# Attention with eleven of sixteen head units as fp32r parts, and a reordered second layer

## What was changed

In the attention phase eleven of sixteen units are split rather than eight; the whole ones are units 0, 6, 7, 8 and 9 of each sixteen. The key parts have two buffers, the query parts are made for up to four heads at a time, the pages of values are fetched by SyncE's queue with one transfer a page (before: four indirect transfers a sequence by GpSimd), and the order of stages on VectorE and ScalarE changes. A one-element memset stands behind VectorE's wait for the scores. The second layer's weights are loaded during the projections, its constants and first rows are made ready in the attention phase, and the projections phase no longer ends with a wait for its stores. The first unit of the projections takes its weights chunk by chunk. In the second layer the product with the ternary kernel is made of two fp32r parts, the quantising of gate and up is handled one after the other rather than together, and the orders of stages on TensorE, ScalarE and VectorE are new.

```diff
 # attention phase
+        SPLITS, KEYS_AHEAD, QUERIES_AHEAD = 2, 3, 4
+        WHOLE = (0, 6, 7, 8, 9)
-        k_hi = sb("k_hi", [P, KEYS], F32R)
+        k_hi = sb("k_hi", [P, SPLITS, KEYS], F32R)
-        q_hi = sb("q_hi", [P, P], F32R)
+        q_hi = sb("q_hi", [P, 2, OG, P], F32R)
...
         def is_split(unit):
-            return unit % 2 == 1
+            return unit % PAIR in split_units
...
+            def load_values(tile, unit):        # SyncE
+                if unit % HK or first_sequence(tile, unit):
+                    return
...
+                wait(sp, pv_done, unit_count(tile, unit) - HK)
+                for j in range(NPP):
...
+                    sp.dma_start(v_seq[par][j % 4 * PSIZE:(j % 4 + 1) * PSIZE, j // 4, :],
+                                 io["v_cache"][bass.ds(page, 1), :, :, :].rearrange("a t h d -> (a t) (h d)")).then_inc(v_loaded[par], 16)
...
-                for c in range(CH):             # GpSimd
-                    nc.gpsimd.indirect_dma_start(v_seq[par][:, c, :], None, values,
-                                                 bass.IndirectOffsetOnAxis(rows_now[:, at, c:c + 1], 0)).then_inc(v_loaded[par], 16)
+            def low_queries(tile, unit):
+                if unit % OG:
+                    return
...
+                nc.gpsimd.tensor_tensor(q_lo[:, slot, first:last, :], q_seq[par][:, h + first:h + last, :],
+                                        q_hi[:, slot, first:last, :].bitcast(F32), ALU.subtract).then_inc(q_lo_made, 1)
...
                 dve.wait_ge(scores_done, n + 1)
+                nc.vector.memset(tick[:, :], 0.0)
...
-            pipeline(dve, TILES, UNITS, [(await_scores, HK), (invert, HK + 1), (mask_and_max, HK), (normalise, HK + 1), (low_keys, HK - 2), (scale_weights, 0), (low_weights, 0)], peeled=2)
+            pipeline(dve, TILES, UNITS, [(await_scores, HK), (mask_and_max, HK), (invert, HK + 1), (low_keys, HK - 2), (normalise, HK + 1), (scale_weights, 0), (low_weights, 0), (make_constants, 0), (keep_last_outs, HK + 4)])
...
-            pipeline(act, TILES, UNITS, [(keep_folded, HK + 8), (high_keys, HK - 2), (keep_turned, HK + 3), (exponentials, HK), (high_weights, 0), (await_parts, 0)] + [(keep_outs(bank), HK + 4 + bank) for bank in range(OG)],
-                     peeled=2)
+            pipeline(act, TILES, UNITS, [(keep_folded, HK + 8), (first_folded, HK), (keep_turned, HK + 3)] + [(keep_outs(bank), HK + 4 + bank) for bank in range(OG)]
+                     + [(exponentials, HK), (high_keys, HK - KEYS_AHEAD), (high_queries, HK - QUERIES_AHEAD), (high_weights, 0)])
 # second layer
-                nc.tensor.matmul(outer[:, :], folded[:, b, :], ffn[:, :], start=True, stop=True).then_inc(ffn_done, 1)
+                nc.tensor.matmul(outer[:, :], keep["folded_lo"][:, b, :], ffn[:, :], start=True, stop=False)
+                nc.tensor.matmul(outer[:, :], keep["folded_hi"][:, b, :], ffn[:, :], start=False, stop=True).then_inc(ffn_done, 1)
...
-            in_order([(add_ffn, 0), (wide_high, 1), (down, 4), (wide_low, 1), (turn_quant, 2), (turn_x, 0), (gate_or_up(0), 2),
-                      (turn_hidden, 1), (gate_or_up(1), 2), (lora_out, 1), (turn_inter, 3)])
+            in_order([(wide_high, 1), (add_ffn, 0), (wide_low, 1), (turn_quant(0), 2), (down, 4), (turn_x, 0), (turn_hidden, 1),
+                      (turn_quant(1), 2), (lora_out, 1), (gate_or_up(0), 2), (gate_or_up(1), 2), (turn_inter, 3)])
...
-            in_order([(round_x, 2), (weigh_best, 1), (keep_quant, 2), (split_x, 0), (keep_hidden, 1), (gate_sigmoid, 2), (to_bf16, 1), (keep_inter, 3)])
+            in_order([(high_folded, 0), (keep_inter, 4), (round_x(0), 2), (weigh_best, 1), (round_x(1), 2), (keep_quant(0), 2), (keep_hidden, 1), (split_x, 0),
+                      (keep_quant(1), 2), (to_bf16, 1), (gate_sigmoid, 2)])
```

More of the change, by code:

```diff
@@ L185, in projections_phase @@
         wo_summed = sem("p_wo_summed")
-        stored = [sem(f"p_stored{i}") for i in range(BANKS)]
+        stored = keep["stored"]
+        zero_made = sem("p_zero_made")
+        eps_made = sem("p_eps_made")
+        raw_loaded = sem("p_raw_loaded")
         first_loaded = sem("p_first_loaded")
@@ L303, in project @@
                 hi, lo = w_of[p % 2][:, 0], w_of[p % 2][:, 1]
-                if t == 0:
+                if t == 0 and p:
                     pe.wait_ge(w_lo_made, (p + 1) * KT)
@@ L312, in project @@
                     pe.wait_ge(crossed_made, u - ROPED + 1 - BANKS)
[L313 to L316, removed]
+                three = ((x_hi, lo), (x_lo, hi), (x_hi, hi))
+                order = [(i, k) for i in range(3) for k in range(KT)] if u else [(i, k) for k in range(KT) for i in range(3)]
+                for i, k in order:
+                    if u == 0 and i == 0:
+                        pe.wait_ge(w_lo_made, k + 1)
+                    ins = nc.tensor.matmul(proj[u % BANKS][:, :], three[i][0][:, t, k, :], three[i][1][:, k, :],
+                                           start=((i, k) == order[0]), stop=((i, k) == order[-1]))
                 ins.then_inc(proj_done, 1)
@@ L691, in attention_phase @@
         v_new_loaded = [sem(f"a_v_new_loaded{i}") for i in range(BPT)]
+        q_loaded = [sem(f"a_q_loaded{i}") for i in range(2)]
         k_hi_made = sem("a_k_hi_made")
@@ L708, in attention_phase @@
         folded_kept = sem("a_folded_kept")
-        w_loaded = [sem(f"a_w_loaded{i}") for i in range(2)]
+        f_hi_made = sem("a_f_hi_made")
+        experts_counted = sem("a_experts_counted")
+        lang_loaded = sem("a_lang_loaded")
+        constant_step = sem("a_constant_step")
+        x_loaded = sem("a_x_loaded")
         scales_loaded = sem("a_scales_loaded")
@@ L722, in attention_phase @@
         parts += [("gate_up", (which, k)) for which in range(2) for k in range(0, KT, 2)]
[L723 to L730, removed]
+        IN_HEADS = KT + IT
         def part_of(tile_of_name, name, at):
@@ L737, in part_at @@
         def part_at(tile, unit, behind):
-            if not isinstance(tile, int):
+            if not isinstance(tile, int) or tile:
                 return None
-            after = tile * UNITS + unit - FIRST_PART - behind
-            return after // PART_EVERY if after >= 0 and after % PART_EVERY == 0 and after // PART_EVERY < len(parts) else None
-        K_LOADS = NPP + 3
+            i, odd = divmod(unit - HK - behind, 2)
+            return i if not odd and 0 <= i < len(parts) else None
+        K_LOADS = NPP + 2
         def unit_count(tile, unit):
@@ L756, in first_sequence, with split_slot, splits_ago, group_heads @@
             return isinstance(tile, int) and tile * UNITS + unit == 0
+        split_units = [unit for unit in range(PAIR) if unit not in WHOLE]
         def is_split(unit):
-            return unit % 2 == 1
+            return unit % PAIR in split_units
         def split_count(tile, unit):
-            return tile * (UNITS // 2) + unit // 2
+            return tile * (UNITS // PAIR) * len(split_units) + unit // PAIR * len(split_units) + split_units.index(unit % PAIR)
+        def split_slot(unit):
+            return split_count(0, unit) % SPLITS
+        def splits_ago(unit, k):
+            at = split_count(0, unit) - k
+            return at // len(split_units) * PAIR + split_units[at % len(split_units)]
+        def group_heads(unit):
+            ours = [u for u in range(unit, unit + OG) if is_split(u)]
+            return ours[0] % OG, ours[-1] % OG + 1
         def group_count(tile, unit):
@@ L771, in seq_of, with last_visit, heads_of @@
             return tile * BPT + unit // HK
+        def last_visit(tile, unit):
+            return isinstance(tile, int) and tile == TILES and unit == -1
+        def heads_of(bank, b, half):
+            dst = heads[:, :, :, b * SEQ:(b + 1) * SEQ].rearrange("p (n i) j t -> p n i j t", i=OG)[:, :, bank]
+            return dst, outs[:, bank, half * 2 * P:(half + 1) * 2 * P].rearrange("p (n j t) -> p n j t", n=HK // OG, j=REP)
         def pair_count(tile, unit):
@@ L788, in load_keys @@
                 wait(sp, masked, unit_count(tile, unit) - HK)
+                if isinstance(tile, int) and (tile, unit) == (0, HK):
+                    for g in range(BANKS):
+                        sp.wait_ge(keep["stored"][g], 16 * (ROPED // BANKS * BPT + (STEPS - ROPED) // BANKS))
                 b_at = bass.ds(b, 1)
                 sp.dma_start(q_seq[par].rearrange("p h f -> p (h f)"),
-                             dram["q"].rearrange("n b p f -> p (n b) f")[:, b_at, :].rearrange("p n f -> p (n f)")).then_inc(k_loaded[par], 16)
+                             dram["q"].rearrange("n b p f -> p (n b) f")[:, b_at, :].rearrange("p n f -> p (n f)")).then_inc(q_loaded[par], 16)
                 sp.dma_start(k_seq[par][:, NPP].rearrange("p h t -> p (h t)"),
@@ L816, in load_weights @@
             def load_weights(tile, unit):
[L817 to L824, removed]
@@ L825, in load_weights @@
```

(207 more changed lines are left out.)

303 lines of the change are left out of this document (129 added, 174 removed).

## The program it belongs to

```python
# layer 0
q = rope(rmsnorm(x @ Wq.T), pos); k = rope(rmsnorm(x @ Wk.T), pos); v = x @ Wv.T
k_all, v_all = concat(k_cache[table], k), concat(v_cache[table], v)   # 512 + 32 keys
probs = softmax(where(valid, q @ k_all.T * SCALE, -1e30))
o = (probs @ v_all) @ Wo.T
x = x + o @ ternary_kernel
# layer 1
logits = x @ Wr.T + 5 * one_hot(language)
gates = softmax over the two best logits
y = x @ W.T + 2 * sum_e gates[e] * (x @ A[e].T) @ B[e].T
y = y.astype(bfloat16)
gate, up = quant(y * inv_gate) @ w_gate.T, quant(y * inv_up) @ w_up.T      # integers within +-127
inter = clip(silu(gate * scales) * (up * scales), -10, 10).astype(bfloat16)
out = x + quant(inter * inv_inter) @ w_down.T * scales
```

## Baseline

| what | value |
|---|---|
| median of three runs | 2108.64 us (2108.36 to 2112.09) |
| the profiled execution: its own time, span of its trace | 2105.82 us, 2104.0 us |
| busy in the span: PE, PE weight load, DVE, ACT, POOL | 97%, 86%, 72%, 72%, 39% |
| mean granted TensorE clock | 0.991 |
| `k_lo` (VectorE, split units only) | 256 times, 893 ns each |
| `k_hi` (ScalarE, split units only) | 256 times, 659 ns each |
| `outer<-ffn,folded_tile` (TensorE, stretch 1920 to 2070 us) | 26 records, 13.3 us busy |
| PE busy in 1880 to 1930 us, and in 2050 to 2104 us | 39.11 of 50 us, 38.63 of 54 us |

### Profiler output for the unedited kernel

The page is one execution under the profiler, slowest core; times in us unless marked ns, Lnnn a source line. Parts: engine busy times, 40 slices in busy tenths (PEclk is TensorE's granted clock), DMA queues, the critical chain, the costliest instruction groups (busy, mean ns, idle before and its releaser), DMA issues. The chain is left out here.

```text
span 2104.0 us, 50124 instructions
## 1 busy us (share of the span) xinstructions
PE 2031.8 (97%) x14864; PEld 1813.3 (86%) x14864; DVE 1507.5 (72%) x4195; ACT 1524.7 (72%) x3858; POOL 817.9 (39%) x1084
## 2 busy tenths in 40 slices
PE   7999999999989999999999999999999999998897
PEld 5888888888868899999999999999999999986775
DVE  2578777777757777777776777776776776765876
ACT  4378888888877787787787787787787787773443
POOL 0066776766753333343333333343333333320000
PEclk9999999999999999999999999999999999999998
DMA  6744443333468878888888888888888888840111
GB/s 177 191 139 123 126 114 102 104 106 104 110 182 292 304 251 268 285 259 264 284 266 257 279 268 258 285 270 253 283 269 262 270 277 261 262 141 26 51 51 36
DMA packets 344660, 426.62 MB, mean 203 GB/s; under 512 B 32049, under 2 KB 279729, under 8 KB 344562
## 3 DMA queue, kind: packets, MB, share of 16 engines
q1 hardware_dynamic: 307312, 293.08, 46.5%
q0 software_dynamic: 36288, 132.14, 18.3%
q10 hardware_dynamic: 962, 0.25, 0.1%
HBM read 370.68 MB, written 54.67 MB: 202 GB/s over the span
## 5 line engine op out<-in xcount | busy, mean ns | idle before, releaser
L1064 PE MATMUL outs<-probs_t,v_seq 128*128 128x128 f32 x4096 | 548.8, 277 | 0.4 <-ACT heads L1003 0.4
L1064 PEld LDWEIGHTS outs<-probs_t,v_seq 128*128 128x128 f32 x4096 | 497.3, 192 | 10.9 <-ACT heads L1003 5.9
L863 POOL TENSOR_TENSOR q_lo<-q_seq,q_hi 128x128 fp32r<-128x128 f32 x256 | 167.9, 656 | 687.8 <-ACT q_hi L956 686.5
L963 ACT ACTIVATE probs_t<-cached_t 128x512 f32<-128x512 f32 x512 | 302.0, 590 | 159.6 <-PE cached_t L1045 159.2
L944 ACT ACTIVATE probs<-scored,top 128x544 f32<-128x544 f32 x512 | 382.4, 747 | 8.2 <-DVE top L888 7.9
L888 DVE CUSTOM_DVE_ANT_0 scored<-scores,mask_rows 128x544 f32<-128x544 f32 x512 | 361.3, 706 | 0.0
L1045 PE MATMUL cached_t<-ident,probs 128*128 128x128 f32 x2048 | 308.3, 273 | 1.1 <-ACT probs_t L963 1.1
L855 POOL DMA_INDIRECT v_seq<-in_v_cache,rows_now x252 | 258.0, 1024 | 81.7 <-issue 81.7
L1035 PE MATMUL scores<-k_seq,q_seq 128*128 128x288 f32 (+1 forms) x1024 | 282.8, 399 | 4.9 <-PEq L105 4.0
L894 DVE RECIPROCAL inverse<-total 128x1 f32<-128x1 f32 x512 | 83.7, 163 | 275.8 <-PE scores L1031 202.7
L1045 PEld LDWEIGHTS cached_t<-ident,probs 128*128 128x128 f32 x2048 | 246.0, 141 | 30.0 <-issue 4.2
(11 more groups left out here) (173 smaller groups left out, 3503.4 us busy)
## 6 DMA issues: line engine op xcount, KB each, us to landing
k_seq<-in_k_turned SPq DMA_DIRECT2D x1024, 128.0 KB, 2.6
q_kept<-staged SPq DMA_DIRECT2D x128, 256.0 KB, 2.3
q_seq<-q_kept SPq DMA_DIRECT2D x64, 512.0 KB, 5.7
mask_rows<-mask_rows_kept SPq DMA_DIRECT2D x64, 272.0 KB, 4.3
v_seq<-in_w_turned SPq DMA_DIRECT2D x48, 256.0 KB, 3.6
v_kept<-staged SPq DMA_DIRECT2D x128, 64.0 KB, 2.4
v_seq<-in_wo_turned SPq DMA_DIRECT2D x16, 512.0 KB, 4.0
k_kept<-staged SPq DMA_DIRECT2D x32, 256.0 KB, 2.3
```

Of the source, the lines that this page charges most:

```text
L963: nc.scalar.activation(probs_t[:, unit % 2, 0:CH, :], cached_t[:, :, :], ACT.Copy).then_inc(cached_kept, 1)
L1064: ins = nc.tensor.matmul(outs[:, i, quad * P:(quad + 1) * P], v_seq[par][:, c, h * D:(h + 1) * D], probs_t[:, unit % 2, c, :], start=(c == ...
```

## Measured

The edit cost 5.4% of the run time.

| what | before | after |
|---|---|---|
| median, timed together | 2110.36 us | 2224.34 us (2223.34 to 2227.37) |
| ratio | | 1.0541, 95% interval 1.0522 to 1.056 |
| span of the trace | 2104.0 us | 2225.5 us |
| end of the projections (last start of `turned`) | 621.8 us | 620.2 us |
| end of attention (last `folded_out<-new_t`) | 1897.1 us | 2050.3 us |

The kernel is 5.4% slower. The second layer is 32 us shorter, and attention 155 us longer.

A forecast was written before the change was run, and what follows sets the result against it. The prediction took TensorE to bound steady attention. Savings of 19 us from splitting more units, 21 in the second layer and 5 at the front summed to 45 us, giving 2064 us, range 2044 to 2088.

The forecast's parts named there:

- TensorE is the limit there: Steady attention: TensorE busy 497 of 500 us, VectorE 366, ScalarE 387, so only shortening TensorE's work was to count.
- The strongest way to a slower kernel: Attention: 352 split units at 2.6 us on VectorE lose 140 us, near 2200 us; slower by over 0.2% had chance 0.07.
- Split units: 24 us less work on TensorE: Attention: 96 more of 512 units split, each about 0.25 us cheaper on TensorE; 19 of 24 us taken.
- The second layer: 21 us: Second layer: ternary product in fp32r parts 7 us, shorter wait for quantised rows 8, constants and rows made early 6.
- The front: 5 us: Kernel's front: first weights' wait ending earlier chunk by chunk 3 us, no wait for the stores 2.
- the sum of 45 us: Whole kernel: forecast saving from attention, second layer and front together, giving about 2064 us.

## Afterwards

### Why the prediction was wrong

The main cause: the change moved the fetching of the cached values from GpSimd (four indirect transfers a sequence) to SyncE (sixteen transfers of 128 KB), and SyncE was already issuing the keys. At 0.51 us an issue, 36 issues and their register loads take 21.1 us a sequence (a quarter of a tile), which is more than the 19.5 that a sequence took in the kernel before. From then on SyncE set the pace, and TensorE waited 98 us for keys. Of the 11.2 us by which a tile of attention grew (from 78.1 to 89.3), 6.6 are this surplus, four times over; the other 4.6 passed at SyncE's turn of the loop over tiles. With that one part undone the kernel took 2059.5 us in place of 2224.3; with that part alone put into the kernel before it took 2259.0 in place of 2108.9.

*"TensorE is the limit there, so what shortens its work counts."* This is the step that failed. It was true of the kernel before, and the sum then priced the computing engines only; the move of the value transfers was left out of it. The trace of the kernel before had the numbers. SyncE's longest wait there was this (its waits: us in total, times, longest):

```profile
SPq L790 <- DVE top L888: 472.0, 62, 11.4
```

472 us in 62 sequences is a pause of 7.6 us in each. Sixteen more issues at the rate of the keys' sixteen are 8.2 us, and the register loads ahead of the keys took 1.3 us there (1320.71 to 1322.01 us, between `mask_rows` and the first `k_seq`). 9.5 us do not fit into 7.6. The turn of the loop could not be priced from that trace, since SyncE waited ahead of 62 of the 64 sequences and nothing tells the two apart.

The Trainium skill, in "DMA: Bandwidth & Descriptors", section "Issuing engines are not separate DMA queues", says that spreading transfers over several engines only saves the sequencer's time to initiate them, "which is usually small relative to the DMA itself". That it saves the sequencer's time agrees with this case. One issue is also the smaller part here, 0.51 us against 2.5 to 2.9 us to landing; but the landings overlapped and the issues did not, and 36 of them with their register loads filled the whole 21.1 us. The Trainium skill, in "Perfetto Trace Analysis", section "What 'DMA-bound' means", names a solid sequencer track as one of the ways to be bound by DMA; SyncE's timeline after the change is close to that case, though of the 0.51 us from issue to issue the DMA instruction itself is only 0.32 to 0.33.

*The strongest way to a slower kernel: VectorE is the limit in runs of split units, about 2200 us.* The time, 2224 us, came near it by luck, for the cause is another one. VectorE was busy 348 of 500 us after the change, less than before. With four large value transfers in place of sixteen and the runs of split units kept, the kernel took 2057.2 us. TensorE's waits for VectorE are real and small: 13 us in that run.

*Split units: 24 us less work on TensorE, of which 19 were to be kept.* Mis-sized. With the queue out of the way, eleven split units against eight gave 6 us (2057.2 against 2063.3). The 0.25 us a unit was read from one stretch of the trace; where neither kind of unit is delayed they take 2.08 and 2.25 us, 0.17 apart (in the trace of the kernel before, the turned probabilities that start at 1013.87, 1016.12 and 1018.20 us show the same), or 16 us for 96 units. Of these, about 13 went into waits for VectorE's masking.

*The second layer: 21 us.* Too little. It went from 207 to 175 us, by 32. A tile took 11.3 us before (in the chain of work that ended last, the first 8 products of gate and up start at 1943.16 and 1954.43 us) and takes 9.6 us after (12 products of `wide` start at 2082.06 and 2091.64 there). The wait for the quantised rows, 20.8 us, is nearly gone, with 2.9 left. Which of the layer's several changes gave how much was not tested.

*The front: 5 us.* The projections end 1.6 us earlier.

With the values fetched by GpSimd again the changed kernel took 2059.5 us, where 2064 was predicted, so the sum of 45 us was near the mark for what it priced. In part that is luck: in that run's trace attention is 12.4 us shorter than before, the second layer 31.7 and the front 2.7, where 19, 21 and 5 were forecast. What was missing was one resource, the issuing engine.

### What to carry to other kernels

When transfers change the engine that issues them, count the issues of each loop iteration on the new engine, multiply them by the measured distance between two issues there, and compare the sum, with its register loads, with that engine's pause in the profile; what the engine spends at the turn of its loop comes on top. An engine that issues without a pause can be the bottleneck although every transfer lands fast and the DMA share does not rise: here transfers landed in 2.5 to 2.9 us and the share stayed at 0.84. Four large transfers in place of sixteen (2057.2 us), or an engine with time to spare (GpSimd, 2059.5 us), took the limit away here.

### What the runs showed of the hardware

The size of a transfer changed little in what its issue cost: four issues of 512 KB took 2.1 us, sixteen of 128 KB took 8.2 to 8.3, each about 0.5 us. The two are not quite alike, for the four had fixed addresses and the sixteen a register for each. The DMA instruction alone lasted 0.43 us at the median for the four and 0.32 for the sixteen.

Where SyncE is the limit, the turn of the loop over tiles costs it more time: in the kernel after, the interval there is 25.8 us (1382.72 to 1408.51) and 21.1 elsewhere, 4.6 us more. With only the value transfers moved to SyncE in the kernel before, it is 24.6 us (1385.32 to 1409.90) against 21.2. These two kernels also show more transfers on an instruction queue (parts of the DMA lists: queue, number, MB, share). First the whole execution after and before, then the kernel after from 900 to 1400 us:

```profile
q14 instruction: 138, 1.12, 0.2%
```

```profile
q14 instruction: 55, 0.45, 0.1%
```

```profile
q14 instruction: 32, 0.26, 0.2%
```

From 900 to 1400 us, where SyncE is inside the loop, the kernel before has no row for this queue, and neither have the runs with four value transfers or with GpSimd fetching the values; with only the value transfers moved to SyncE there are 32 again. Two of them start in the pause from 1403.25 to 1408.51 us. So the loads of instructions come with SyncE's longer loop, and some fall into its turn; that the 4.6 us are spent on them is likely but was not tested.
